# A convolution by split products: float16 planes and tap weights with scales found on the chip, and strips with their own memory

## What was changed

Planes and weights are split in float16 in place of fp32r. Float16 has less range, so both are scaled by powers of two that are found on the chip: one for each of the 128 channels from the sum of the magnitudes of its projection weights (DVE and a matmul), by which ACT scales the projected rows as it copies them out, and one for the weights from the sum of squares of the tap weights, which are loaded a second time, squared and summed by ACT, summed over partitions by a matmul, and turned to a power of two by DVE and POOL. The weights take their factor where they are split, the bias takes it on DVE, and the exponential of the softmax takes it back by its scale. The strips, which shared memory with the convolution, now have their own, apart from the fifth; ACT in place of POOL makes the first five, between the products of the three heads, and the sixth is made a little later.

```diff
--- before.py
+++ after.py
@@ -79,6 +79,10 @@
 ZG = 4
 ZSUB = [(0, 2), (2, 4), (4, 6), (6, 7)]
 STRIPS = 5
+WPART, WFREE = 112, NO * KH * NO // 112
+EXPONENT = 0x7F800000
+SMALLEST = 2.0 ** -40
+WTOP = 2.0 ** 15
 
 
 PT = CP // 4
...
@@ -93,7 +97,7 @@
       ("value_sum", 0, 1), ("tok_n", 2), ("residual", 1), ("windows", -1, 0), ("value_sum", 0, 2), ("tok_t", 1),
       ("value_sum", 0, 3), ("windows", -1, 1), ("gram", 2))
 ONCE = {0: [("soft_max", UNITS - 2)], 1: [("soft_exp", UNITS - 2)], 2: [("probs", UNITS - 2)],
-        3: [("soft_max", UNITS - 1)], 4: [("soft_exp", UNITS - 1), ("strip", 5)], 6: [("probs", UNITS - 1)],
+        3: [("soft_max", UNITS - 1)], 4: [("soft_exp", UNITS - 1)], 6: [("probs", UNITS - 1), ("strip", 5)],
         8: [("strip", 6)]}
 
 SLOT = (("ln2_n", 1), ("attn", 0), ("hidden", 2, 0), ("ln2", 0), ("hidden", 2, 1),
@@ -106,14 +110,15 @@
 
 def order():
 
-    out = [("single",), ("w", ZERO)] + [("raw", 0, n) for n in range(4)]
+    out = [("single",), ("sum_sq",)] + [("raw", 0, n) for n in range(3)] + [("largest",), ("w", ZERO), ("raw", 0, 3)]
     out += [("spin_raw", 16), ("xf", 0, 0), ("qk", 0, 0), ("comb", HALF)]
     early = {(0, 0): [("w", HALF), ("qk", 0, 1), ("comb", TWO), ("xf", 0, 1)], (0, 1): [("xf", 0, 2)], (0, 2): [("xf", 0, 3)], (0, 5): [("xf", 1, 0)],
              (1, 0): [("xf", 1, 1)], (1, 5): [("xf", 2, 0)], (2, 0): [("xf", 2, 1)]}
     late = {(0, 0): [("comb", MTWO)], (0, 1): [("comb", ONE)], (0, 2): [("comb", MONE), ("bias",)],
             (0, 3): [("raw", 1, 1)], (0, 4): [("raw", 1, 3)], (1, 1): [("xf", 1, 2)], (1, 2): [("raw", 2, 1)],
             (1, 3): [("raw", 2, 3), ("xf", 1, 3)], (2, 1): [("xf", 2, 2)], (2, 3): [("xf", 2, 3)],
-            (2, 4): [("strip", t) for t in range(4)]}
+            (0, 6): [("strip", 0)], (1, 0): [("strip", 1)], (1, 5): [("strip", 2)], (1, 6): [("strip", 3)],
+            (2, 6): [("strip", 4)]}
     mid = {(0, 3): [("raw", 1, 0)], (0, 4): [("raw", 1, 2)], (1, 2): [("raw", 2, 0)], (1, 3): [("raw", 2, 2)]}
     prep = 0
     for h in range(NH):
...
@@ -232,18 +236,24 @@
 
 
 
+        ones = sb("ones", [128, 128])
+        sc = sb("sc", [128, 12])
+        gk = sb("gk", [128, NP]); wsc = sb("wsc", [128, NP])
+        wmax = sb("wmax", [WPART, 1])
+        strips = [sb(f"strip{t}", [CA, NB1 * SR * QW]) for t in range(STRIPS - 1)]
+
         with ExitStack() as conv_ctx:
             dx = conv_ctx.enter_context(nc.sbuf_tensor("dx", [128, 6, PN], F32))
             gx = conv_ctx.enter_context(nc.sbuf_tensor("gx", [128, 4, PN], F32))
             rx = conv_ctx.enter_context(nc.sbuf_tensor("rx", [128, 2, PN], F32))
             pl = conv_ctx.enter_context(nc.sbuf_tensor("pl", [128, NP, PN], F32))
-            qkh, qkl = (conv_ctx.enter_context(nc.sbuf_tensor(n, [128, NP, PN], F32R)) for n in ("qkh", "qkl"))
-            wch, wcl = (conv_ctx.enter_context(nc.sbuf_tensor(n, [128, 2 * NP - 1, YT * 2 * NO], F32R))
+            qkh, qkl = (conv_ctx.enter_context(nc.sbuf_tensor(n, [128, NP, PN], F16)) for n in ("qkh", "qkl"))
+            wch, wcl = (conv_ctx.enter_context(nc.sbuf_tensor(n, [128, 2 * NP - 1, YT * 2 * NO], F16))
                         for n in ("wch", "wcl"))
         vh = sb("vh", [NQ, VR, 4, 128], F16)
         vl = sb("vl", [NQ, VR, 4, 128], F16)
-        strips = [sb(f"strip{t}", [CA, NB1 * SR * QW]) for t in range(STRIPS)]
-        assert 2 * VR * 4 * 128 * 2 + 2 * NB1 * SR * QW * 4 <= (6 + 4 + 2 + NP) * PN * 4
+        strips.append(sb("strip4", [CA, NB1 * SR * QW]))
+        assert 2 * VR * 4 * 128 * 2 + NB1 * SR * QW * 4 <= (6 + 4 + 2) * PN * 4
         z_sb = sb("z_sb", [CA, 2, CB * NH * T * T])
         zx = sb("zx", [128, N])
         xo = sb("xo", [C, 2, CP])
...
@@ -284,8 +294,17 @@
         s_tap = s_tap.rearrange("p (k n) -> p k n", k=WIN)
         s_mix = lg[0:NO, :, :].rearrange("p x n -> p (x n)")[:, 0:3 * dm_n].rearrange("p (k n) -> p k n", k=3)
 
+        s_abs = ev[0:CA, 0, 0:NH * KH]
+        s_flat = pl[:, :, :].rearrange("p k n -> p (k n)")[0:WPART, TWO * PN:TWO * PN + WFREE]
+
+        def expo(n):
+            return sc[:, n:n + 1].bitcast(I32)
+
...
@@ -420,6 +445,8 @@
                     (wqk[C:CA, :, HD:2 * HD], b_qkv[C:2 * C].rearrange("(a h o) -> a h o", a=1, h=NH))):
                 e.dma_start(dst, src, allow_slow_non_contiguous=True).then_inc(w_qk_in, 16)
             e.dma_start(s_raw, w_dm.rearrange("o c y x -> o (c y x)")).then_inc(w_dm_in, 16)
+            e.dma_start(s_flat, w_dm.rearrange("o c y x -> (o c y x)").rearrange("(p n) -> p n", p=WPART))\
+             .then_inc(w_flat_in, 16)
 
...
@@ -472,6 +499,9 @@
             e.memset(xp[:, (HP - PAD) * WP - PAD:HP * WP], 0.0)
             const(e.memset(bass.AP(xp, PAD * WP + PAD + W, [[HP * WP, CA], [WP, H - 1], [1, 2 * PAD]]), 0.0))
             const(e.memset(xp_v[C:CA, PAD:PAD + H, PAD:PAD + W], 1.0))
+            const(e.memset(ones[:, :], 1.0))
+            for k in range(NP):
+                const(e.memset(gk[:, k:k + 1], GSCALE[k] * WTOP))
             const(e.memset(bass.AP(pl, INF * PN + TILES - 1, [[NP * PN, 128], [TILES, ROWP]]), 0.0))
             assert made[0] == N_CONST_QK
 
...
@@ -487,31 +517,29 @@
             e.wait_ge(geps_ok, 1)
             e.tensor_tensor(gdv[:, 3:4], gdv[:, 3:4], mhalf[0:C, 0:1], ALU.pow).then_inc(gn_rs, 1)
 
+            e.wait_ge(z_ok2, 2)
+            e.tensor_tensor(sc[:, z_inv:z_inv + 1], sc[:, z_sq:z_sq + 1], mhalf[:, 0:1], ALU.pow).then_inc(z_ok2, 1)
+
             e.wait_ge(tap_ok, 2)
             e.wait_ge(tapd_ok, 1)
             e.memset(s_ring.rearrange("p k (y c) -> p k y c", c=KH)[:, :, 0:WIN + 2:WIN + 1, :], 0.0).then_inc(ring_ok, 1)
 
             def strip_part(t):
 
-                if t == 0:
+                if t == STRIPS - 1:
                     e.wait_ge(qk_lo, NP * NH)
                     const(e.memset(vh[:, :, :, CA:128], 0.0))
                     const(e.memset(vl[:, :, :, CA:128], 0.0))
                     assert made[0] == N_WIN
-                elif t in (2, 3):
-                    e.wait_ge(conv_ok, NP * (NH - 1) + (1 if t == 2 else 5))
-                elif t == 4:
-                    e.wait_ge(al_ok, 2 * UNITS)
-                elif t >= STRIPS:
-                    e.wait_ge(win_ok, 7 * (t - STRIPS + 1))
-                src = bass.AP(xp, 2 * T * t * WP, [[HP * WP, CA], [T, NB1], [WP, SR], [1, QW]])
-                dst = strip_buf[t % STRIPS].rearrange("p (b y x) -> p b y x", y=SR, x=QW)
-                e.tensor_copy(dst, src).then_inc(strip_ok, 1)
-                if t == 4:
+                    e.wait_ge(conv_ok, NP * NH)
                     const(e.memset(tok[:, :, :, C:CA], 1.0))
                     const(e.memset(thl[:, 0, :, :, CA:128], 0.0))
                     const(e.memset(thl[:, 1, :, :, CA:128], 0.0))
                     assert made[0] == N_ALL
+                elif t >= STRIPS:
+                    e.wait_ge(win_ok, 7 * (t - STRIPS + 1))
+                    e.wait_ge(strip_ok, t)
+                    e.tensor_copy(strip_dst(t), strip_src(t)).then_inc(strip_ok, 1)
 
             def qk(h, k):
 
@@ -523,7 +551,7 @@
                 e.wait_ge(qk_hi, gg + 1)
                 if h:
                     e.wait_ge(conv_ok, gg - NP + 1)
-                e.tensor_tensor(qkl[:, k, :], pl[:, k, :], qkh[:, k, :].bitcast(F32), ALU.subtract).then_inc(qk_lo, 1)
+                e.tensor_tensor(qkl[:, k, :], pl[:, k, :], qkh[:, k, :], ALU.subtract).then_inc(qk_lo, 1)
 
             def rstd(n):
                 e.wait_ge(mv_ok, n + 1)
...
@@ -572,7 +600,15 @@
             e.wait_ge(w_qk_in, 16 * 3)
             for m in range(2):
                 e.transpose(PS[6 + m][0:C, 0:C], s_qkv[:, m, :], ident[0:C, 0:C]).then_inc(wqk_pe, 1)
+            e.wait_ge(abs_ok, 1)
+            for f in range(2):
+                for h in range(NH):
+                    last = e.matmul(gn_ps[64 * f:64 * f + 64, 4:5], s_abs[:, h * KH:(h + 1) * KH], mhalf[0:CA, 0:1],
+                                    start=(h == 0), stop=(h == NH - 1))
+            last.then_inc(sum_mm, 1)
             spin(8, tok1_ps)
+            e.wait_ge(sc_ok, 2)
+            e.matmul(gn_ps[:, 8:9], ones[:, :], sc[:, q_pow:q_pow + 1], start=True, stop=True).then_inc(sum_mm, 1)
 
...
@@ -611,6 +647,10 @@
                     last = e.matmul(raw_bank(g)[64 * f:64 * f + 64, 0:(r1 - r0) * WP], wqk[:, h, :],
                                     xp_v[:, 2 * r0 + f:2 * r1:2, :], start=True, stop=True)
                 last.then_inc(raw_mm, 1)
+
+            def largest():
+                e.wait_ge(wmax_ok, 1)
+                e.matmul(gn_ps[:, 12:13], ones[0:WPART, :], wmax[:, :], start=True, stop=True).then_inc(wmax_mm, 1)
 
             def conv(h, k, part):
 
...
@@ -820,11 +860,18 @@
                 copy(tap_dst(0, 5, 4), tap_src(0, 5, 4)).then_inc(tap_ok, 1)
                 copy(tap_dst(5, 7, 1), tap_src(5, 7, 1)).then_inc(tap_ok, 1)
 
+            def largest():
+
```

(88 more changed lines are left out.)

## The program it belongs to

```python
# x: (8, 96, 56, 56) float32; NUM_HEADS = 3, WIN = 7, hd = 32
qkv = einsum('oc,bchw->bohw', w_qkv, group_norm(x)) + b_qkv
qk = concat([(q * hd ** -0.5), k], axis=1)              # 64 channels a head
attn = conv2d(qk, w_dm, padding=3) + b_dm + bias_table  # w_dm: (49, 64, 7, 7)
attn = softmax(attn, axis=49 taps)
out = sum over the 49 shifts of v_pad * attn
x = x + einsum('oc,bchw->bohw', w_proj, out) + b_proj
t = tokens(x)
t = t + linear_attention(layernorm(t))                  # no softmax, 6 heads
t = t + feed_forward_fp8(layernorm(t))                  # 96 -> 384 -> 96
```

## Baseline

| what | us |
| --- | --- |
| time, median of three | 304.98 |
| the profiled execution's own time | 305.62 |
| its span, slowest core (core 2) | 303.9 |
| PE, DVE, ACT, POOL busy | 257.0, 217.8, 121.0, 80.4 |
| tap weights landed (the first ACT copy of them starts) | 13.26 |
| DVE's transform of the first head starts, ends | 19.17, 25.07 |
| first and last matmul of the convolution start | 26.52, 158.41 |
| one ACT pass over 3136 columns (x) | 2.90 |
| granted clock from 30 to 40, 40 to 50, 50 to 160 us | 0.67, 0.89, 1.00 |

### Profiler output for the unedited kernel

One profiled execution on the slowest core, in us unless ns is written; L12 is line 12 of the kernel. 1 busy time (PEld: TensorE's weight loads), 2 busy tenths in 40 slices (PEclk: granted clock), 3 DMA queues, 4 the chain that ended last, 5 costly groups with the idle time before them and its releaser, 6 DMA issues.

```text
span 303.9 us, 5130 instructions; the slowest of 8 cores (298.4 to 303.9 us)
## 1 busy us (share of the span) xinstructions
PE 257.0 (85%) x1922; PEld 183.6 (60%) x1922; DVE 217.8 (72%) x507; ACT 121.0 (40%) x249; POOL 80.4 (26%) x96
## 2 busy tenths in 40 slices
PE   1996899999998998997994888989999947696771
PEld 0344787667875686776882588658888524343420
DVE  2697699459986798688978776468777641679862
ACT  1260123323334432214130455356766320077882
POOL 8410001213311113113094000075222230134442
PEclk9996679999999999999998655699999975759555
DMA  7700000000000000000000000000000000000111
GB/s 163 160 0 2 1 0 2 0 0 2 0 1 2 0 0 1 2 0 1 2 0 0 0 2 2 1 3 2 2 2 2 2 1 0 0 2 24 43 38 55
DMA packets 3552, 3.98 MB, mean 13 GB/s; under 512 B 2230, under 2 KB 3287, under 8 KB 3479
## 3 DMA queue, kind: packets, MB, share of 16 engines
q1 hardware_dynamic: 3528, 3.66, 5.0%
HBM read 2.45 MB, written 1.20 MB: 12 GB/s over the span
## 4 chain that ended last, share of the span: by engine, by line
PE 39%; DVE 24%; issue 21%; POOL 9%; ACT 3%; DMA 2%; POOLq 0%; DVEq 0%; ACTq 0%
PE bank L627 10%; PE bank L728 6%; PE bank L699 6%; PE bank L717 5%; POOL qkl L526 4%; PE bank L555 3%; POOL trs L532 3%; DVE pl L1024 2%; DMA x<-in_x 2%; DVE tst L1171 2%; DVE al L1150 2%; PE bank L680 1%; DVE lg L990 1%; PE bank L667 1%; PE bank L754 1%
## 5 line engine op out<-in xcount | busy, mean ns | idle before, releaser
L627 PE MATMUL bank<-qkh,wch 128*98 128x392 f32 x156 | 61.1, 392 | 3.1 <-DVE qkl L1077 3.0
L627 PE MATMUL bank<-qkl,wch 128*98 128x392 f32 x156 | 59.5, 381 | 0.0
L627 PE MATMUL bank<-qkh,wcl 128*98 128x392 f32 x156 | 59.1, 379 | 0.0
L526 POOL TENSOR_TENSOR qkl<-pl,qkh 128x465 fp32r<-128x465 f32 x18 | 22.7, 1264 | 111.4 <-ACT qkh L812 111.4
L627 PEld LDWEIGHTS bank<-qkh,wch 128*98 128x98 f32 x156 | 27.1, 174 | 14.0 <-issue 7.3
L1155 DVE TENSOR_TENSOR vl<-bank,vh 100x388 f16<-100x388 f32 x49 | 25.0, 558 | 10.8 <-ACT vh L812 10.8
L627 PEld LDWEIGHTS bank<-qkh,wcl 128*98 128x98 f32 x156 | 27.2, 174 | 6.0
L627 PEld LDWEIGHTS bank<-qkl,wch 128*98 128x98 f32 x156 | 27.1, 174 | 5.0
L699 PE MATMUL bank<-ident,strip 97*100 97x97 f32 x196 | 24.5, 275 | 1.3 <-DVE vl L1155 1.2
L880 ACT ACTIVATE ex<-ex 98x392 f32<-98x392 f32 x12 | 6.4, 530 | 44.7 <-DVE ex L1127 44.7
L812 ACT ACTIVATE vh<-bank 100x388 f16<-100x388 f32 x49 | 21.9, 502 | 3.9 <-PE bank L699 3.5
(11 more groups left out here) (168 smaller groups left out, 508.3 us busy)
## 6 DMA issues: line engine op xcount, KB each, us to landing
out<-xo SPq DMA_DIRECT2D x7, 168.0 KB, 2.0
ah<-in_L_conv_w_dm SPq DMA_DIRECT2D x1, 600.2 KB
x<-in_x SPq DMA_DIRECT2D x1, 504.0 KB, 5.7
x<-in_x SPq DMA_DIRECT2D x1, 336.0 KB, 6.5
x<-in_x SPq DMA_DIRECT2D x2, 168.0 KB, 6.9
ws<-in_L_ffn_W SPq DMA_DIRECT2D x2, 144.0 KB
ws<-in_L_conv_w_qkv SPq DMA_DIRECT2D x1, 108.0 KB
wa<-in_L_attn_Wqkv SPq DMA_DIRECT2D x1, 108.0 KB
```

The lines of the kernel that those rows point to most:

```text
L526: e.tensor_tensor(qkl[:, k, :], pl[:, k, :], qkh[:, k, :].bitcast(F32), ALU.subtract).then_inc(qk_lo, 1)
L627: last = e.matmul(conv_bank(gg), wt[:, weight(k, part), y * 2 * NO:(y + 1) * 2 * NO], rhs, start=(part == 0 and y == 0 and term == 0), sto ...
```

## Timing with the edit

Change in run time: +2.3%.

The changed kernel takes 312.5 us (median of four runs, 311.69 to 313.24) against 305.36 us for the kernel before in the same runs: a ratio of 1.0232, with a 95% interval of 1.0165 to 1.0300. Forecast were 297 us, with a range of 290 to 304. The change makes the kernel 2.3% slower.

What follows compares the result with a forecast made beforehand. PE was taken to bound the convolution. 305.0 less 8 for products and 3.3 at the seam, plus 3.5 at the start and 0.5 for strips, gave 297.7, leaned to 297 us; range 290 to 304.

Steps and rivals of the forecast that it cites:

- the start: Before the convolution: second weight load, squares and short steps in a row put the first product at 30 instead of 26.5 us, 3.5 us lost.
- 8 for the products: Convolution: cheaper two-byte products give PE back 12 us, of which 8 us count, since DVE steps sit between products.
- 3.3 at the seam: Behind the convolution: without POOL's strip copies over them, two DVE steps of 2.2 us fall to 0.55 us, 3.3 us gained.
- 0.5 for the strips: Convolution: strip copies on ACT, 2 us each, can delay a plane by a microsecond once or twice, 0.5 us lost.
- strongest way to the other side: Longer start wait and DVE-bound gaps keep half clock for 20 us more of products: 9 us or more, 307; slower chance 0.08.
- The 1.3 us that the sum gave to the squares on ACT: At the start: ACT squares 1372 columns of tap weights in about 1.3 us, scaled from 2.9 us for 3136.
- the 12 us that it started from: Convolution: some 400 of 468 products at full clock, 0.03 us saved each, give PE back 12 us.
- the share of them that arrives: Convolution: 8 of PE's 12 us, because DVE is busy 23.1 of 30 us and its steps sit between products.
- The clock in the heads: Convolution: some 400 of 468 products were taken at full clock; more half clock appeared only in the slower case, 9 us and more.

## Review

### Why the prediction was wrong

The prediction was 297 us, a gain of 8 us; measured were 312.5 us, a loss of 7. The main cause of the loss is the finding of the scales at the start. With the scales given as constants, and everything else of the change kept, the kernel took 306.0 us, 1.0038 of the time before, where the full change took 1.0232: 1.9% or 5.9 us of the 7 are the finding. Its trace shows the first product of the convolution at 27.4 us, where the kernel before had it and the changed kernel has 35.2.

The larger part of the miss is elsewhere. Without the start the forecast was 294.2 us (305.0 less 8 for the products, less 3.3 at the seam between the last product and the softmax behind it, plus 0.5 for the strips), and with the scales given the kernel took 306.0. So some 12 us of the miss are not the start but the three heads, which were to be 7.5 us shorter and came out 3.9 us longer in the whole change, and some 4 us are the start.

- **The start, forecast at 3.5 us, measured at 7.8.** The forecast named the chain rightly (a second load, the squares on ACT, short steps on DVE, PE and POOL ahead of DVE's transform), but added up the durations of its steps. Two things were missed. First, the sum of squares stands in PE's fixed order behind three projections of the rows, and everything on DVE stands behind that sum. Where the matmuls ran at full speed in both kernels, it took 17.7 us from the normalising of the image to the first product, against 12.0 us before: 5.7 us for the chain alone. Second, PE now waits 1.1 us for the first short step, and on six of eight cores the matmuls behind it run at half speed: on the slowest core the granted clock is 0.70 from 12 to 20 us and 0.50 from 20 to 32 us, eight fillers (matmuls that only keep PE busy) take 3.60 instead of 1.96 us, and the 17.7 us become 21.3. The kernel before was not free of this: its slowest core had 1.00 and 0.92 up to 26 us, other cores down to 0.77 and 0.50. On two cores the same wait was not followed by half speed. With the fillers moved ahead of that wait, seven of eight cores ran them at full speed, the first product came at 32.5 us and the kernel took 309.6 us. The forecast named the clock as its strongest way to the other side, by a longer wait at the start and gaps behind DVE, and left it out of the sum. It came in part: at the start itself, in the first head (1.5 us more than with the scales given) and behind the waits of the later heads. The 1.3 us that the sum gave to the squares on ACT were hidden behind slow projections: without the squares and the second load the first product came at 32.4 us.
- **The products, forecast at 8 us gained, measured at 5.4 alone and at none in the whole.** The pace of a float16 product was right: 0.182 us against an estimate of 0.18. The gain of one was not: 0.205 less 0.182 is 0.023 us, and the sum took 0.03, from 0.21 less 0.18. So the 12 us that it started from are about 9. The step that failed is the share of them that arrives. It was read from DVE's busy share, 23 of 30 us, as if idle DVE were spare. But DVE's idle time lies in waits of its own for ACT and PE, inside one chain: maximum, difference, exponential on ACT, sum, reciprocal, transform, plane. (With float16 alone, on core 4 from 60 to 157 us, DVE waited 4.8 us for ACT's exponentials and 3.6 us for PE ahead of the maxima.) With float16 alone on the kernel before, the three heads became 5.4 us shorter, three waits of PE of 2.1 to 2.5 us were left (1.6, 0.8 and 0.8 before), and the kernel took 302.8 us (0.9922).
- **The factors in memory, not priced at all.** The diff gives the exponential and the copies a factor from memory where they had a constant. Each ACT step goes from 0.53 to 0.62 us or from 0.77 to 0.86. On float16 alone this took the three heads from 125.0 to 128.3 us and the kernel from 302.8 to 305.1 us. That is nearly all that float16 had gained. Only some 0.7 us of the 3.3 are the longer steps, by the cores that kept the full clock in both; the rest are products at half speed. The Trainium skill has the price of a step on its page "ScalarE: Activation LUTs", under "What ACT_TABLE_LOAD costs": each pointer operand of one value per partition adds about 93 ns to an ACTIVATE. The trace agrees, 622 against 532 ns.
- **The strips, forecast at 3.3 us gained at the seam and 0.5 us lost in the heads.** The gain was right: 6.6 us became 3.4, and the two DVE steps went from 2.2 to 0.56 us. The loss was not 0.5 us. With the strips back on POOL, the second and third head took 4.8 us less and the seam 4.3 us more, and the kernel 312.7 us, as before that edit. ACT is busy 43% of the span, but at the places where the strips were put, PE waits for what stands behind them: 3.9 us for a copy of 0.26 us, and 2.2 us with the strips on POOL. Here the prediction priced delayed planes, and not the small copies of the weight preparation and the projected rows, for which PE waits.
- **The clock in the heads, in the sum at nothing.** Before, the granted clock was 1.00 from 60 us to the last product. On the slowest core of the changed kernel it was 0.83 in three stretches of ten microseconds (100 to 110, 130 to 140 and 150 to 160 us), each with or behind one of PE's three longest waits. By the distance of two starts, 15 to 33 products a core ran at half speed in the second and third head, 0.327 us each in place of 0.183: 2.2 to 4.8 us. With float16 alone these two heads took 79.0 us and in the whole change 86.7; some 3 of these 7.7 us are the lower clock and the others are longer waits.

Added up by kernels, in ratios to the kernel before: float16 alone 0.9922, with factors in memory 0.9988, with the strips on ACT and their own memory 1.0038, with the scales found on the chip 1.0232. The last step is the largest by far. What stays open is the third of these steps: putting the strips back changed nothing, so its 0.5% may be noise or something else in the change. Two smaller differences behind the seam are open as well. The stage up to the first projection is 1.3 us longer, of which 1.0 us shows with float16 alone already. From the first projection to the last matmul the changed kernel has 105.4 us against 108.0, but all its variants that were traced with the same steps there have 107.7 to 108.5, so this gain belongs to that one execution.

### What to carry to other kernels

A quantity found on the chip costs more than its steps when it stands in a fixed order ahead of work that does not need it: follow each engine's order to what stands behind the new wait, and price the matmuls behind a wait of PE at half clock too. An engine's idle share is no measure of what it can take; a copy of 1.9 us on a 43% busy engine made PE's wait 1.7 us longer where PE waits for what stands behind it. To read a chain's length, compare cores that ran at the same clock, from the same step on. And a change from a constant to an operand in memory is an edit with a price, to be counted for each step of the chain that bounds.

### What the runs showed of the hardware

- The product in float16 starts every 0.182 us at a recorded clock of 1.00, and the same product in fp32r every 0.205 us; at the recorded half clock both start every 0.33 us. Weight loads took 0.12 us in float16 and 0.17 us in fp32r. The Trainium skill, "TensorE: Matmul & The Clock Gate", under "Wait — 56ns, not 53.3ns?", puts the start-to-start time of back-to-back warm matmuls at their columns by 2.4 GHz and 2.5 ns; an estimate from that page is 0.166 us for 392 columns. The trace, where every product has a weight load of its own, has 0.182, and the measurement decides.
- The recorded clock does not always fit the matmuls beside it: on core 2 of the changed kernel it reads 1.00 from 12 to 32 us, while the eight fillers take 3.60 us and the twelve matmuls of the rows 5.23 us, the times of the half clock on core 4. The distance of two starts was the surer measure.
- In the second and third head every product at half speed stands behind a wait of PE of 2.1 us or more. Waits of 3.8 to 4.0 us in the changed kernel were followed by them on all eight cores; waits of 2.1 to 2.7 us, with float16 alone or with factors in memory, on some cores and not on others.
- A factor from memory costs an ACT step 0.09 us, and a DVE step of the low weights 0.06 us (624 against 567 ns for 392 columns).
- POOL copies of 1.9 us stretched DVE steps that read and write SBUF from 0.55 to 2.2 us again in the kernel with float16 alone. With ACT copies of the same strips, 1.88 us each, one such step that shared 0.4 us with a copy kept its 0.56 us; the next, beside a copy on ACT and a step on POOL at once, took 1.43 us. None ran beside an ACT copy alone from start to end, so that such a copy costs DVE nothing is not shown.
- With a second load of 600 KB at the start the first ACT copy of the tap weights starts at 14.3 us as the median of the cores, and at 13.4 us before. The cores lie further apart than that (12.8 to 15.4 us before, 13.3 to 16.5 after), and without the second load the first product did not start earlier.
